# A recommendation tower on one core: dot products sample by sample in strips of the array, layers in another order, the last relus on two engines

## The chip, the cores and the metric

The kernel runs on one core of a Trainium2 chip. The metric is the device time of one execution in microseconds; the median of three runs of the kernel before is 116.97 us (116.58 to 116.97).

## The reference

For 512 samples, 27 embedding rows of 128 numbers are looked up in 27 tables of 1,000 to 125,000 rows. All 351 dot products between two of a sample's 27 vectors, with 16 dense numbers behind them, go through three layers. Everything is float32.

```python
def _tri_indices(num_feas):
    return np.array([i * num_feas + j for j in range(1, num_feas) for i in range(j)], dtype=np.int32)
dot = jnp.einsum('bnd,bmd->bnm', inputs, inputs)
flat = dot.reshape(inputs.shape[0], num_feas * num_feas)
z = flat[:, idx]                       # 351 per sample
h = jnp.concatenate([z, dense_ctx], axis=1)
h = jnp.maximum(h @ W_top1 + b_top1, 0.0)   # 367 -> 512
h = jnp.maximum(h @ W_top2 + b_top2, 0.0)   # 512 -> 256
y = h @ W_top3                              # 256 -> 1
```

## The kernel before

**Vectors.** `vec` holds, for each of the 128 dimensions (partitions), 512 samples with 32 places each, 27 of them used. 11 small tables (8 or 10 chunks of 128 rows) are loaded whole, and their rows are picked by one-hot matmuls: VectorE and ScalarE write `hot` (1 where the sample's id is the row), TensorE multiplies it with the table in two parts, `table_hi` (written by ScalarE) and `table_lo` (by VectorE), 92 chunks in all, 512 columns each. ScalarE copies each table's result from `acc_ps` into `vec`. For the other 16 features GpSimd issues 64 indirect DMAs of 128 rows (8 samples x 16 features) into `raw`. TensorE turns them over, four at a time (a "turn", 32 samples, into `turn_ps`), and ScalarE copies a turn into `vec`.

**Dot products.** The 512 samples are 16 units of 32. A unit ("gram", line 379) is eight matmuls, each for a quad of four samples: 123 columns of `vec` are loaded as weights (four samples in places of 32), 4 x 27 = 108 are streamed, and of the result only the four diagonal blocks of 27 x 27 are used, block s in partitions 32 s and up, columns 27 s and up. The profile shows each float32 matmul as two passes of a load and a matmul, so a unit is 16 of each. `gram_ps` has two buffers; unit u waits until ScalarE (blocks 0 and 1) and VectorE (blocks 2 and 3) have copied unit u - 2 into `dots`. The places between the samples in `vec` are zeroed by VectorE at the start (line 538), since the matmul reads them.

**Layers.** The sample groups have 128, 128, 128, 64 and 64 samples. When a group's units are copied, SyncE writes `dots` to DRAM and loads them back as `pairs` (three DMAs; of the last group one each is issued by SyncE, ScalarE and GpSimd). A tile of 128 samples then has seven layer steps: four of layer 1 (line 418, three matmuls, six passes), two of layer 2 (line 426, eight passes) and layer 3 (line 432, two matmuls with one loaded column). Each result goes to one of three `acc_ps` banks and is read by ScalarE: relu with bias (lines 500, 508), or a copy to `y` (line 513).

**Order.** `plan()` writes one list of steps, and TensorE, ScalarE and VectorE all walk through it in order, each doing its part. Turns 0 to 3 stand behind tables 4, 6, 8 and 9; turn u + 1 stands ahead of unit u. The layers of tile 0 begin behind unit 7, those of tile 1 behind unit 11, in ones and twos, those of tile 2 behind unit 15, those of tile 3 at the end. On ScalarE, the issue of the last group's DMA (line 268) stands behind the last layer 1 relu of tile 2, and in ScalarE's queue everything behind it waits for it. Semaphores are counted: `acc_read` counts the banks that ScalarE has read.

## Time and profile before

| | |
|---|---|
| median of the runs | 116.97 us |
| the profiled execution | 116.64 us |
| its span | 114.6 us |
| TensorE busy | 106.2 us, 93% |
| VectorE, ScalarE, GpSimd busy | 61.1, 67.2, 67.9 us |
| dot products (line 379), passes | 256 |
| turns (line 364), passes | 64 |

The span is what the trace covers; the rest of the execution's time lies around it. "PE" rows are matmuls, whose ends are modelled: a single one shows its latency, and how fast they follow each other is read from groups of them. "PEld" rows are the loads of weights. "Idle" in square brackets is how long the engine had nothing to do ahead of the row, with what ended it.

### The profile page before, as it was taken

To read this page: it belongs to the slowest core of one execution; us is meant where nothing else is said; L and a number is where in the kernel's file an instruction comes from. 1 tells how busy PE (TensorE), PEld (TensorE's weight loads), DVE (VectorE), ACT (ScalarE), POOL (GpSimd) and SP (SyncE) were. 2 spreads that over 40 slices of the span, in tenths; PEclk is the share of its full clock that TensorE was granted. 3 is DMA by queue.
4 is the path that set the end of the run, shared out by engine and by line. 5 is a ranking of instruction groups with operands and counts; after the bars stand their busy time and mean duration, and the time that the engine had idled before them with its cause. 6 is when DMAs were issued, how large, how long until landed. Compare 5 with 4: busy or idle time off the path is not lost.

```text
span 114.6 us, 2007 instructions
## 1 busy us (share of the span) xinstructions
PE 106.2 (93%) x700; PEld 91.5 (80%) x700; DVE 61.1 (53%) x152; ACT 67.2 (59%) x123; POOL 67.9 (59%) x73
## 2 busy tenths in 40 slices
PE   4998999999999999997899997799999999997892
PEld 4966666768778778774899996799979999796790
DVE  5498999999999999992134324022012221120000
ACT  4177999987897783752226646355455554361442
POOL 3487877777777777877767777777776300002000
PEclk9999999999999999999999999999999999999999
DMA  2899785788779899322111543543213514021100
GB/s 67 266 343 402 275 316 209 203 279 249 209 255 304 231 326 247 97 68 64 50 46 46 170 140 109 173 137 109 62 59 89 177 45 142 19 73 40 28 0 6
DMA packets 9206, 17.56 MB, mean 153 GB/s; under 512 B 2744, under 2 KB 4821, under 8 KB 9115
## 3 DMA queue, kind: packets, MB, share of 16 engines
q1 hardware_dynamic: 6846, 12.90, 34.6%
q0 software_dynamic: 2080, 4.23, 12.4%
q10 hardware_dynamic: 270, 0.29, 0.9%
q8 instruction: 6, 0.10, 0.3%
q14 instruction: 4, 0.03, 0.1%
HBM read 15.20 MB, written 2.21 MB: 152 GB/s over the span
## 4 chain that ended last, share of the span: by engine, by line
PE 61%; DMA 13%; DVE 10%; issue 5%; SPq 4%; ACT 2%; ACTq 1%; DVEq 0%
PE gram_ps L379 18%; PE acc_ps L402 12%; PE acc_ps L404 12%; PE acc_ps L418 7%; DVE hot L530 6%; DMA scratch<-dots 6%; DMA table<-in_tables 5%; PE acc_ps L426 5%; PE turn_ps L364 5%; DVE table_lo L521 3%; DMA pairs<-scratch 2%; PE acc_ps L432 2%; SPq L268 1%; ACTq L268 1%; ACT table L508 1%
## 5 line engine op out<-in xcount | busy, mean ns | idle before, releaser
L339 POOL DMA_INDIRECT raw<-in_tables,row_index x64 | 66.4, 1037 | 22.0 <-issue 19.2
L402 PE MATMUL acc_ps<-hot,table_hi 128*128 128x512 f32 x92 | 37.9, 412 | 0.6 <-DVE table_lo L521 0.3
L404 PE MATMUL acc_ps<-hot,table_lo 128*128 128x512 f32 x92 | 36.3, 395 | 0.0
L530 DVE TENSOR_SCALAR hot<-ids_rows,row_number 128x512 fp32r<-128x512 int32 x81 | 35.0, 482 | 0.7 <-DMA ids_rows<-in_pick_ids 0.7
L558 DVE COPY dots<-gram_ps 27x216 f32<-27x216 f32 x32 | 12.2, 380 | 37.1 <-PE gram_ps L379 36.9
L379 PE MATMUL gram_ps<-vec 128*123 128x108 f32 x256 | 29.8, 271 | 1.1 <-issue 1.1
L379 PEld LDWEIGHTS gram_ps<-vec 128*123 128x123 f32 x256 | 28.6, 187 | 1.8 <-issue 1.8
L402 PEld LDWEIGHTS acc_ps<-hot,table_hi 128*128 128x128 f32 x92 | 17.4, 189 | 8.2 <-DVE table_lo L521 4.1
L493 ACT COPY dots<-gram_ps 27x216 f32<-27x216 f32 x32 | 10.5, 329 | 18.2 <-PE gram_ps L379 18.0
L404 PEld LDWEIGHTS acc_ps<-hot,table_lo 128*128 128x128 f32 x92 | 17.5, 190 | 3.3
L521 DVE TENSOR_TENSOR table_lo<-table,table_hi 128x384 fp32r<-128x384 f32 (+2 forms) x33 | 17.3, 525 | 0.5 <-ACT table_hi L447 0.5
L474 ACT COPY vec<-acc_ps 128x512 f32<-128x512 f32 x11 | 12.2, 1107 | 4.1 <-PE acc_ps L404 4.1
L418 PE MATMUL acc_ps<-pairs,w_sb 128*128 128x128 f32 (+2 forms) x96 | 12.3, 277 | 1.5 <-DMA pairs<-scratch 1.5
L418 PEld LDWEIGHTS acc_ps<-pairs,w_sb 128*128 128x128 f32 (+2 forms) x96 | 11.3, 191 | 1.9 <-issue 1.9
L447 ACT CAST table_hi<-table 128x1024 fp32r<-128x1024 f32 (+1 forms) x10 | 11.2, 1116 | 1.9 <-DMA table<-in_tables 1.7
L479 ACT COPY vec<-turn_ps 128x512 f32<-128x512 f32 x16 | 10.2, 636 | 0.7 <-PE turn_ps L364 0.3
L459 ACT ACTIVATE hot<-away 128x512 fp32r<-128x512 f16 x11 | 7.0, 633 | 5.2 <-PE acc_ps L404 5.0
L364 PE MATMUL turn_ps<-identity,raw 128*128 128x128 f32 x64 | 9.7, 273 | 0.0
L268 POOL DMA_DIRECT2D pairs<-scratch x1 | 0.7, 660 | 14.8 <-DMA scratch<-dots 14.8
L500 ACT ACTIVATE table<-acc_ps,b_sb 128x128 f32<-128x128 f32 x16 | 5.9, 367 | 4.8 <-PE acc_ps L418 4.7
L426 PE MATMUL acc_ps<-table,w_sb 128*128 128x128 f32 x64 | 8.5, 280 | 0.0
L364 PEld LDWEIGHTS turn_ps<-identity,raw 128*128 128x128 f32 x64 | 7.6, 142 | 0.8 <-issue 0.2
(21 smaller groups left out, 38.6 us busy)
## 6 DMA issues: line engine op xcount, KB each, us to landing
table<-in_tables SPq DMA_DIRECT2D x8, 512.0 KB, 4.1
ids_rows<-in_pick_ids SPq DMA_DIRECT2D x10, 256.0 KB, 4.0
table<-in_tables SPq DMA_DIRECT2D x2, 640.0 KB, 4.0
scratch<-dots SPq DMA_DIRECT2D x3, 364.5 KB
raw<-in_tables,row_index POOLq DMA_INDIRECT x64, 2.9
scratch<-dots SPq DMA_DIRECT2D x3, 175.5 KB
pairs<-scratch SPq DMA_DIRECT2D x9, 58.5 KB
w_sb<-in_w SPq DMA_DIRECT2D x1, 512.0 KB
```

The costliest lines, as they stand in the source:

```text
L339: pool.indirect_dma_start(raw[:, n, :], None, tables, bass.IndirectOffsetOnAxis(ap=row_index[:, n:n + 1], axis=0))\
L364: last = pe.transpose(turn_ps[:, x, :], raw[:, first + x, :], identity[:, :])
L379: last = pe.matmul(gram_ps[0:QUAD_COLUMNS, u % 2, x, 0:QUAD * FEATURES], quad.rearrange("d s f -> d (s f)")[:, 0:QUAD_COLUMNS], quad[:, :, ...
L402: pe.matmul(bank, table_hi[:, i % SPLITS, c * DIM:(c + 1) * DIM], rows, start=(c == 0), stop=False)
L404: last = pe.matmul(bank, table_lo[:, i % SPLITS, c * DIM:(c + 1) * DIM], rows, start=False, stop=final)
L418: last = pe.matmul(bank[:, 0:P], w1_sb[0:k, c, g * P:(g + 1) * P], pairs[0:k, c, t * P:(t + 1) * P], start=(c == 0), stop=(c == PAIR_CHUNK ...
L426: last = pe.matmul(bank[:, 0:P], w2_sb[:, c, g * P:(g + 1) * P], h1[:, c, :], start=(c == 0), stop=(c == OUT1 - 1))
L447: act.copy(table_hi[:, i % SPLITS, wide(i)], table[:, i % TABLES, wide(i)]).then_inc(hi_made, 1)
L474: act.copy(vec[:, :, t], acc_ps[:, use % ACCS, :]).then_inc(acc_read, 1)
L521: dve.tensor_tensor(table_lo[:, i % SPLITS, a:b], table[:, i % TABLES, a:b], table_hi[:, i % SPLITS, a:b].bitcast(F32), ALU.subtract).then ...
L530: dve.tensor_scalar(hot[:, (CHUNK_FIRST[i] + c) % HOT_SLOTS, :], ids_rows[:, i % IDS_SLOTS, :], row_number[:, kind_of(i), c:c + 1], None, ...
L558: last = dve.tensor_copy(dots_at(s, u), gram_read(s, u))
```

## The change

- **Dot products.** A unit is now 32 matmuls, one for each sample: 27 columns are loaded and 27 streamed. Sample s of a quad writes its block to partitions 32 s and up, columns 0 to 26, so that it uses the strip of 32 array columns that belongs to these partitions. The zeroing of `vec` and its semaphore go.
- **One turn more before the dot products.** Turn 4 stands behind table 10.
- **Layers.** Those of tile 0 stand behind units 8 to 11, two steps each; layer 1 of tile 1 behind units 12 to 14; layers 2 and 3 of tile 1 and all of tile 2 behind unit 15.
- **Table 0.** The first two matmuls with `table_hi` stand ahead of the first with `table_lo`.
- **Last tile.** Two of the four layer 1 relus, one of the two layer 2 relus and the last copy are made by VectorE, counted by a semaphore of their own.

```diff
-TURN_AFTER = (4, 6, 8, 9)
+TURN_AFTER = (4, 6, 8, 9, 10)
...
+LAYER_STEPS = [(1, o) for o in range(OUT1)] + [(2, o) for o in range(OUT2)] + [(3, 0)]
+
+BEHIND_UNIT = {u: [layer(0, *x) for x in LAYER_STEPS[2 * (u - 8):2 * (u - 7)]] for u in range(8, 12)}
+BEHIND_UNIT |= {u: [layer(1, *x) for x in LAYER_STEPS[a:b]] for u, a, b in ((12, 0, 2), (13, 2, 3), (14, 3, 4))}
...
-        if u % 4 == 3 and u >= 7:
-            waiting = layers(u // 4 - 1)
-        if u < UNITS - 1 and waiting:
-            n = 1 if u % 4 == 3 else 2
-            order.extend(waiting[:n])
-            waiting = waiting[n:]
-    order.extend(waiting)
-    order.extend(layers(LAST))
+        order.extend(BEHIND_UNIT.get(u, ()))
+
+    order.extend(layer(1, *x) for x in ((2, 0), (2, 1)))
+    order.extend(layer(2, 1, o) for o in range(OUT1))
+    order.append(layer(1, 3, 0))
+    order.extend(layer(2, 2, o) for o in range(OUT2))
+    order.append(layer(2, 3, 0))
+    order.extend(layer(LAST, *x) for x in LAYER_STEPS)
...
+    by_dve = {layer(LAST, 1, 1), layer(LAST, 1, 3), layer(LAST, 2, 1), layer(LAST, 3, 0)}
...
         def gram_read(s, u):
-            return gram_ps[32 * s:32 * s + FEATURES, u % 2, :, s * FEATURES:(s + 1) * FEATURES]\
+            return gram_ps[32 * s:32 * s + FEATURES, u % 2, :, 0:FEATURES]\
...
-                        first = u * UNIT + x * QUAD
-                        quad = vec[:, first:first + QUAD, :]
-                        last = pe.matmul(gram_ps[0:QUAD_COLUMNS, u % 2, x, 0:QUAD * FEATURES],
-                                         quad.rearrange("d s f -> d (s f)")[:, 0:QUAD_COLUMNS], quad[:, :, 0:FEATURES],
-                                         start=True, stop=True)
+
+                        for s in range(QUAD):
+                            rows = vec[:, u * UNIT + x * QUAD + s, 0:FEATURES]
+                            last = pe.matmul(gram_ps[32 * s:32 * s + FEATURES, u % 2, x, 0:FEATURES], rows, rows,
+                                             start=True, stop=True)
...
+                    early = FIRST_PARTS[0][1] if i == 0 else 0
+                    for c in range(early):
+
+                        if c == 0:
+                            pe.wait_ge(hi_made, 1)
+                        pe.wait_ge(hot_made, c + 1)
+                        pe.matmul(bank, table_hi[:, 0, c * DIM:(c + 1) * DIM], hot[:, c, :], start=(c == 0), stop=False)
...
-            dve.memset(vec.rearrange("d (q s) f -> d q s f", s=QUAD)[:, :, 0:QUAD - 1, FEATURES:], 0.0).then_inc(padded, 1)
...
+                elif step in by_dve:
+                    use = acc_use[step]
+                    dve.wait_ge(acc_done, use + 1)
+                    if kind == "layer3":
+                        dve.tensor_copy(y[:, t * P:(t + 1) * P], acc_ps[0:1, use % ACCS, 0:P]).then_inc(acc_read_dve, 1)
+                    else:
+                        to, bias = (h1[:, g, :], b1_sb) if kind == "layer1" else (h2[:, t % 2, g, :], b2_sb)
+                        dve.tensor_scalar(to, acc_ps[:, use % ACCS, 0:P], bias[:, g:g + 1], 0.0, ALU.add, ALU.max)\
+                           .then_inc(acc_read_dve, 1)
```

TensorE from the end of the one-hot matmuls (line 404, in the changed kernel 425) to unit 4. Line 379 is a unit of the kernel before (eight matmuls each), 364 a turn. Before:

```order
L404 MATMUL acc_ps<-hot,table_lo 128x512
L379 MATMUL gram_ps<-vec 123x108 x24
L364 MATMUL turn_ps<-identity,raw 128x128 x4
L379 MATMUL gram_ps<-vec 123x108 x8
L364 MATMUL turn_ps<-identity,raw 128x128 x4
L379 MATMUL gram_ps<-vec 123x108 x8
```

Now, where line 393 is a unit (32 matmuls each) and 378 a turn:

```order
L425 MATMUL acc_ps<-hot,table_lo 128x512
L378 MATMUL turn_ps<-identity,raw 128x128 x4
L393 MATMUL gram_ps<-vec 27x27 x128
L378 MATMUL turn_ps<-identity,raw 128x128 x4
L393 MATMUL gram_ps<-vec 27x27 x32
```

Turn 4 stood behind three units and now stands ahead of all; the first four units follow each other.

TensorE from turn 15 to the layers of tile 3. Lines 418, 426 and 432 are layers 1, 2 and 3. Before:

```order
L364 MATMUL turn_ps<-identity,raw 128x128 x4
L379 MATMUL gram_ps<-vec 123x108 x8
L426 MATMUL acc_ps<-table,w_sb 128x128 x4
L432 MATMUL acc_ps<-table,w_sb 1x128 x2
L379 MATMUL gram_ps<-vec 123x108 x8
L418 MATMUL acc_ps<-pairs,w_sb 128x128 x12
L426 MATMUL acc_ps<-table,w_sb 128x128 x8
L432 MATMUL acc_ps<-table,w_sb 1x128 x2
L418 MATMUL acc_ps<-pairs,w_sb 128x128 x12
```

Now, with layers 1, 2 and 3 in lines 439, 447 and 453:

```order
L378 MATMUL turn_ps<-identity,raw 128x128 x4
L393 MATMUL gram_ps<-vec 27x27 x32
L439 MATMUL acc_ps<-pairs,w_sb 128x128 x3
L393 MATMUL gram_ps<-vec 27x27 x32
L447 MATMUL acc_ps<-table,w_sb 128x128 x8
L439 MATMUL acc_ps<-pairs,w_sb 128x128 x12
L453 MATMUL acc_ps<-table,w_sb 1x128 x2
L447 MATMUL acc_ps<-table,w_sb 128x128 x8
L453 MATMUL acc_ps<-table,w_sb 1x128 x2
L439 MATMUL acc_ps<-pairs,w_sb 128x128 x12
```

Between the last two units one layer 1 step stands in place of a layer 2 step and layer 3; behind the last unit layer 2 and layer 3 of tile 1 are added to the work of tile 2.

ScalarE around the issue of the last group's DMA (in the changed kernel line 280). Lines 523, 531 and 536 are the relus of layers 1 and 2 and the copy of layer 3, lines 514 the copies of dots. Now:

```order
L514 COPY dots<-gram_ps 27x27x8 x2
L531 ACTIVATE table<-acc_ps,b_sb 128x128 x2
L523 ACTIVATE table<-acc_ps,b_sb 128x128 x4
L280 DMA pairs<-scratch 117x1x64
L536 COPY table<-acc_ps 1x128
L531 ACTIVATE table<-acc_ps,b_sb 128x128 x2
L536 COPY table<-acc_ps 1x128
L523 ACTIVATE table<-acc_ps,b_sb 128x128 x2
L531 ACTIVATE table<-acc_ps,b_sb 128x128
```

The DMA still stands behind the four relus of tile 2; ahead of them the relus of tile 1's layer 2 came in, and behind the DMA its copy.

## Rows read from the trace of the kernel before

**Rows 1.** The page: busy time; granted clock in 40 slices.
```profile
PE 106.2 (93%) x700; PEld 91.5 (80%) x700; DVE 61.1 (53%) x152; ACT 67.2 (59%) x123; POOL 67.9 (59%) x73
...
PEclk9999999999999999999999999999999999999999
```

**Rows 2.** The chain that ended last: start us, us, what; 24 to 100 us.
```profile
24.21 0.49 PE acc_ps L402
...
53.69 1.15 issue
54.84 5.38 PE gram_ps L379 x48
...
60.66 1.72 PE gram_ps L379 x16
...
72.41 0.91 PE acc_ps L418 x6
...
84.54 0.59 PE turn_ps L364 x4
...
94.86 0.44 PE turn_ps L364 x4
...
97.00 0.92 PE acc_ps L426 x8
...
98.75 1.91 PE gram_ps L379 x16
```

**Rows 3.** Groups of instructions: busy us, mean ns; idle before, what ended it.
```profile
L558 DVE COPY dots<-gram_ps 27x216 f32<-27x216 f32 x32 | 12.2, 380 | 37.1 <-PE gram_ps L379 36.9
L379 PEld LDWEIGHTS gram_ps<-vec 128*123 128x123 f32 x256 | 28.6, 187 | 1.8 <-issue 1.8
...
L418 PE MATMUL acc_ps<-pairs,w_sb 128*128 128x128 f32 (+2 forms) x96 | 12.3, 277 | 1.5 <-DMA pairs<-scratch 1.5
```

**Rows 4.** Instructions in order of time around layer 3 of tile 0; durations of line 432.
```profile
84.16 0.38 PE L432 MATMUL acc_ps<-table,w_sb 128*1 128x128 f32 x2
...
84.47 0.42 PEld L364 LDWEIGHTS turn_ps<-identity,raw 128*128 128x128 f32 x4 [0.22 <-issue]
...
L432 PE MATMUL acc_ps<-table,w_sb x16: 269/271/272, 83.6 to 112.5; 128*1 128x128 f32 x16
```

**Rows 5.** Instructions in order of time: the first loads of the dot products.
```profile
54.81 5.23 PEld L379 LDWEIGHTS gram_ps<-vec 128*123 128x123 f32 x48 [1.56 <-issue]
```

**Rows 6.** The gathers: landing of line 339's DMAs; the last one issued; the last pairs.
```profile
DMA to landing us min/median/max: 2.4/2.9/6.6
...
88.86 0.94 POOL L339 DMA_INDIRECT raw<-in_tables,row_index  x1 [0.30 <-issue]
...
pairs<-scratch POOLq DMA_DIRECT2D x1, 29.2 KB, 2.2
```

**Rows 7.** Instructions in order of time behind the last unit.
```profile
100.48 2.86 PE L418 MATMUL acc_ps<-pairs,w_sb 128*128 128x128 f32 x24
...
103.18 2.00 PE L426 MATMUL acc_ps<-table,w_sb 128*128 128x128 f32 x16
103.38 0.37 ACT L500 ACTIVATE table<-acc_ps,b_sb 128x128 f32<-128x128 f32 x1 [0.30 <-PE acc_ps L418]
104.38 1.62 ACTq L268 DMA_DIRECT2D pairs<-scratch  x1
...
106.04 0.62 ACT L508 ACTIVATE table<-acc_ps,b_sb 128x128 f32<-128x128 f32 x2 [2.30 <-PE acc_ps L426]
...
106.55 0.60 PE L432 MATMUL acc_ps<-table,w_sb 128*1 128x128 f32 x4 [1.37 <-ACT table L508]
...
107.16 2.92 PE L418 MATMUL acc_ps<-pairs,w_sb 128*128 128x128 f32 x24
```

**Rows 8.** VectorE at the start: the memset and what follows it.
```profile
1.22 1.66 DVE L538 MEMSET vec<- 128x1920 f32 x1 [1.22 <-PEq L609]
3.71 0.23 DVE L540 CUSTOM_DVE_ANT_0 row_index<-index_in 128x128 uint16<-128x128 uint16 x1 [0.83 <-DMA index_in<-in_index]
```

More of the change, by code:

```diff
@@ L78 @@
 WIDE = FEATURES + STEPS
-QUAD_COLUMNS = (QUAD - 1) * 32 + FEATURES
 PAIR_N = 9
@@ L87, with layer @@
 WEIGHT_LOADS = PAIR_CHUNKS + 4
+def layer(t, n, o):
+    return f"layer{n}", t, o
+LAYER_STEPS = [(1, o) for o in range(OUT1)] + [(2, o) for o in range(OUT2)] + [(3, 0)]
+BEHIND_UNIT = {u: [layer(0, *x) for x in LAYER_STEPS[2 * (u - 8):2 * (u - 7)]] for u in range(8, 12)}
+BEHIND_UNIT |= {u: [layer(1, *x) for x in LAYER_STEPS[a:b]] for u, a, b in ((12, 0, 2), (13, 2, 3), (14, 3, 4))}
 def plan():
     order = []
-    def layers(t):
-        return [("layer1", t, o) for o in range(OUT1)] + [("layer2", t, o) for o in range(OUT2)] + [("layer3", t, 0)]
     turned = 0
@@ L104, in plan @@
             turned += 1
-    waiting = []
     for u in range(UNITS):
@@ L128, in build @@
     acc_use = {s: n for n, s in enumerate(s for s in order if s[0] in ("onehot", "layer1", "layer2", "layer3"))}
+    by_dve = {layer(LAST, 1, 1), layer(LAST, 1, 3), layer(LAST, 2, 1), layer(LAST, 3, 0)}
+    acc_steps = sorted(acc_use, key=acc_use.get)
+    acc_count = {s: sum((x in by_dve) == (s in by_dve) for x in acc_steps[:acc_use[s] + 1]) for s in acc_steps}
     with ExitStack() as ctx:
@@ L203, in build @@
         acc_read = sem("acc_read")
+        acc_read_dve = sem("acc_read_dve")
         gram_done = sem("gram_done")
@@ L208, in build, with wait_read @@
         block = ctx.enter_context(nc.Block())
+        def wait_read(engine, step):
+            engine.wait_ge(acc_read_dve if step in by_dve else acc_read, acc_count[step])
         def wide(i):
@@ L314, in _ @@
                     load_pairs(sp, g, c, pairs_in[GROUPS[g][0] // P])
-            sp.wait_ge(acc_read, acc_use["layer3", LAST, 0] + 1)
+            wait_read(sp, layer(LAST, 3, 0))
+            for t in range(LAST):
+                wait_read(sp, layer(t, 3, 0))
             sp.dma_start(out.rearrange("b o -> o b"), y[:, :]).then_inc(y_out, 16)
@@ L369, in _ @@
                     if u == 0:
-                        pe.wait_ge(padded, 1)
-                        pe.wait_ge(acc_read, acc_use["onehot", PICKED - 1, 0] + 1)
+                        wait_read(pe, ("onehot", PICKED - 1, 0))
                     pe.wait_ge(turn_read, turn_use["turn", u, 0] + 1)
@@ L398, in _ @@
                             pe.wait_ge(last_hot_made, i + 1)
-                        else:
+                        elif c >= early:
                             pe.wait_ge(hot_made, hots_by_dve(i) + c + 1)
                         rows = hot[:, n % HOT_SLOTS, :]
-                        pe.matmul(bank, table_hi[:, i % SPLITS, c * DIM:(c + 1) * DIM], rows,
-                                  start=(c == 0), stop=False)
+                        if c >= early:
+                            pe.matmul(bank, table_hi[:, i % SPLITS, c * DIM:(c + 1) * DIM], rows,
+                                      start=(c == 0), stop=False)
                         last = pe.matmul(bank, table_lo[:, i % SPLITS, c * DIM:(c + 1) * DIM], rows,
@@ L424, in _ @@
                         if g == 0:
-                            pe.wait_ge(acc_read, acc_use["layer1", t, c] + 1)
+                            wait_read(pe, layer(t, 1, c))
                         last = pe.matmul(bank[:, 0:P], w2_sb[:, c, g * P:(g + 1) * P], h1[:, c, :],
@@ L430, in _ @@
                     for c in range(OUT2):
-                        pe.wait_ge(acc_read, acc_use["layer2", t, c] + 1)
+                        wait_read(pe, layer(t, 2, c))
                         last = pe.matmul(bank[0:1, 0:P], w3_sb[:, c:c + 1], h2[:, t % 2, c, :],
@@ L494, in _ @@
                     last.then_inc(gram_read_act, 1)
+                elif step in by_dve:
+                    continue
                 elif kind == "layer1":
@@ L559, in _ @@
                     last.then_inc(gram_read_dve, 1)
+                elif step in by_dve:
+                    use = acc_use[step]
[6 more added lines that the diff above has]
+                           .then_inc(acc_read_dve, 1)
 def pair_rows():
```

3 lines of the change are left out of this document (1 added, 2 removed).

## The prediction

> **What bounds the kernel now.** I read the page's totals first, then the chain that ended last, then single rows of the two stages that the change touches. The totals show TensorE busy for 93% of the span and its granted clock at nine tenths or more in every slice [rows 1]; 2.4 GHz is the upper of its two levels. The chain says where that matters. Up to 24.2 us VectorE is its last link; from there to 53.7 TensorE runs the one-hot matmuls without a gap, waits 1.15 us while ScalarE copies the last table's vectors, and starts the dot products [rows 2]. From 54.84 to 100.5 it is TensorE again: 16 units of dot products at 1.72 us (16 passes of one load and one matmul, 107 ns each), turns at 0.44, layer steps, and a 1.5 us wait for the first tile's pairs, which ends at 72.41 [rows 2, 3]. Behind the last unit the bound changes: dots to DRAM and back, then ScalarE, whose relus stand behind a DMA issue of 1.62 us; TensorE waits 1.37 us for them and starts the last tile at 107.16 [rows 7]. From there to the end it is 7.4 us of matmuls, relus and the output's DMA.
>
> **The dot products.** A quad was one matmul with 123 loaded and 108 streamed columns; now each sample has its own, 27 by 27. In passes: 256 become 1024, 16 per unit become 64. Before, a unit cost 16 x 107 ns = 1.72 us; so the change is even on this part at 1.72 / 64 = 26.8 ns a pass. No row shows a pass this small. The nearest ones: loads of 123 columns come every 107 ns [rows 2, 3], and the layer steps with 128 every 113 (24 in 2.70 us, 100.48 to 103.18) [rows 7]; a pass with one loaded and 128 streamed columns takes 108 (the second of two begins 0.38 less 0.27 us after the first) [rows 4]. All go with the columns, at 0.84 to 0.87 ns for each; with everything in proportion 27 columns take 23 ns. At the upper clock level two clocks for each of 128 streamed columns would be 106.7 ns; that fits the 108, and leaves 1 to 5 ns of these intervals that may be fixed, so 24 to 27.5 ns, an estimate. I take 26: a unit is 64 x 26 = 1.66 us. The bounds from the rows are far wider. Above: a load and its matmul one after the other, 50 ns; or the 31 ns that lie between a first load and its matmul at 54.81 and 54.84 [rows 2, 5], which would make some 33. Below: four strips that work side by side, some 14.
>
> **Changes of the array's layout.** The third layer's matmul (one loaded column) is the only one before that uses a strip of the array, and its rows show what the change of layout costs: two such matmuls start at 84.16, the second 0.11 later at 84.27, and the next, a full-width turn, starts at 84.47; the load had to stand idle for 0.22 [rows 4]. So 0.20 us lie between two starts where 0.11 is usual: 0.1 us a change, as an estimate. In the chain the turn behind it takes 0.59 instead of 0.44, the unit behind it 1.91 instead of 1.72 [rows 2]; bounds 0 and 0.2. Now each unit is such a stretch of strips between full-width turns and layers. Up to turn 15 there are 21 changes (into units 4 to 13, out of units 3 to 13), before there were 2: 19 x 0.1 = 1.9 us. The Trainium skill, TensorEngine Tiling (Array Packing), Key Properties, says that changing the tiling mode, not just the tile, drains the engine. The trace agrees as far as it goes, and if a change of strip drained it too, against that rule, each sample would pay 0.1.
>
> **What goes away or moves before the last gather.** Turn 4 moves from between units 2 and 3 into the 1.15 us in which TensorE waits for ScalarE at 53.69 [rows 2]: minus 0.44. Its rows are there, and ScalarE, idle between the table's copy and the first unit's end 1.72 us after 54.84, has room for the turn's copy. The first layer 1 now comes behind unit 8, not 7. That unit and its turn (2.2 us) fill that wait: minus 1.5, and what is late next is nothing, since the pairs land before 72.4 and unit 8 ends near 73. Of tile 1, one step of layer 1 (0.68) moves behind turn 15 and one of layer 2 (0.92) behind unit 15. The third layer of tile 0 stands behind unit 11, so its wait for a relu goes: its two halves began at 83.6 and 84.16, of which 0.2 are work, 0.3 the wait [rows 4]. Together 3.8 us: turn 15 would come at 94.86 - 3.8 = 91.05, plus 1.9 for layouts, and less 14 x 0.055 = 0.8 for the units: 92.2.
>
> **The gathers then decide.** The last indirect DMA is issued at 88.86, and landing takes 2.9 us in the median, 6.6 at most [rows 6]. So the rows of unit 15 are there at about 91.8, and at the latest when turn 15 ran without a wait, 94.86. I take 92.4. Before, the gathers were hidden by up to 3 us; a faster unit than I assume is not worth more there. From turn 15: 0.44 + 1.66 + 0.68 + 1.66 and three changes of layout make 4.74, and the last unit ends at 97.1 against 100.48.
>
> **The tail.** Behind it stand more steps than before: layer 2 of tile 1 (16 passes, 1.85), layer 1 of tile 2 (2.70), plus 0.1: 101.8. The last relu of tile 2 ends some 0.57 later, as 103.18 and 103.75 did; ScalarE then issues its DMA (the dots have landed, 97.1 + 3.9 = 101.0), 1.62 us, copies tile 1's output (0.25) and makes the relus of layer 2; with 0.51 from the first relu to the third layer and 0.61 to the last tile [rows 7], that tile starts at 102.35 + 1.62 + 0.25 + 0.51 + 0.61 = 105.35. The pairs issued at 102.35 take 2.2 us [rows 6] and are there at 104.6, if they are as quick as the one from GpSimd's queue. So only 1.8 of the 3.4 us are left: queued behind the issue on ScalarE's own queue are the very relus that TensorE wants.
>
> **The relus shared.** In the last tile a relu takes 0.37 on ScalarE and TensorE needs 0.67 for a step, so nothing waited for them; only the very last one is on the path. VectorE copies 216 columns of PSUM in 0.38 [rows 3]; in proportion 128 would take 0.23; I take 0.30, between the two. Worth 0 to 0.1; I take 0.05. The last copy (0.25 on ScalarE) may lose as much.
>
> **The rest.** The memset of 1.66 us ended before the index landed (VectorE idle for 0.83) [rows 8]: nothing. The first two high matmuls earlier are nothing either, since TensorE still waits for VectorE at 24.2 [rows 2]. The copies of dots keep their sizes, the waits of output order change no queue.
>
> **Sum.** 114.6 - 1.8 = 112.8 us of span; with 2.0 around it (116.64 less 114.6) 114.8; the median of the runs was 0.33 above the profiled one: **115.1**, 1.6% faster. Each nanosecond a pass is worth 16 x 64 = 1.02 us once turn 15 waits for TensorE, so it is even at about 27.8 ns, 2 ns above what I take. That is narrow, and it is the argument's weakest place.
>
> **Rivals.**
> Strips side by side: 14 ns a pass, 0.9 us a unit. For it: the passes go to separate columns and outputs, and loads overlap matmuls already: 256 loads of 187 ns each fill just 28.6 us [rows 3]. Against: a sample's two passes share a strip, and no row shows two at a time. TensorE waits for the gathers; turn 15 at 92.0, last unit at 95.2, last tile 8.25 later at 103.45: 3.7 less, 113.2. The Trainium skill, TensorE: Matmul & The Clock Gate, Part 3, has matmuls in separate tiles start about 4 ns apart, which is this case; nothing in the trace of before tests it.
> Slower: a small pass has a fixed price. Place: every unit, between a load and its matmul. At 33 ns it adds 7 x 1.02: 122.2; without overlap, at 50, some 25 us: 140. It decides from 27.8 ns on. For it: the 31 ns of [rows 2, 5], and that nothing under 107 has been sustained. Against: the unit's rows, where loads and matmuls of 107 ns share the same 107. The same page, same part, lets a load overlap a running matmul only when the row group differs, and here it is the same; by that it would be 50 ns. The trace contradicts it at full width: 16 loads of 123 columns and 16 matmuls of 108 fit in one 1.72 us [rows 2].
> No change: passes near 28 ns, or changes of layout at 0.15 and gathers landing at 94: 116.5 to 117.5.
>
> **Chances.** Forecast 0.42, side by side 0.25, fixed price 0.27, no change 0.06. Half a percent, 0.6 us, is about what a measurement of this kernel can tell from no change. Nearly all of the forecast's own range, 114.4 to 116.6, is faster: 0.64 faster, 0.09 same, 0.27 slower. The range for the time is 112.6 to 120; what it leaves out is mostly the far part of the fixed price.
>
> **What would show it.** The rows of the new matmul: 64 in 1.5 to 1.75 us confirm 26 ns, under 1.1 strips side by side, over 1.9 the fixed price. Idle time of the load next to each turn near 0.2 shows the layout's price. A wait of the turn for the gathers near 92 shows that stage's bound. ScalarE's relus behind its DMA, with TensorE waiting for them before the last tile at about 105, shows the tail. I am wrong if units take over 1.8 us, if the clock falls in the unit stage, or if samples in neighbouring strips pay the 0.1 of a layout each.

## The result and the profile after

The changed kernel takes 112.25 us (median of 4 runs, 112.22 to 117.98), the kernel before 116.78 beside it (4 runs, 116.42 to 116.97): ratio 0.9615, 95% interval 0.958 to 0.965. That is 4.5 us less; forecast were 1.9 less (115.1), and the time lies 0.35 us below the low end of the range. The direction was right, the size was not. A run over 1.5% above the fastest of its kernel, as that of 117.98 us, is left out of the ratios and their intervals, here and below, but not of the medians.

First the page of the changed kernel: busy times, busy share of TensorE and its granted clock in 40 slices, the queue that loads instructions, and the engines' shares of the chain.

```profile
span 110.3 us, 3544 instructions
...
PE 94.9 (86%) x1468; PEld 76.5 (69%) x1468; DVE 61.0 (55%) x155; ACT 65.7 (60%) x119; POOL 66.7 (60%) x73
...
PE   4988999999999999999782967699982299999992
...
PEclk9999999999999999999999999999999755999999
...
q8 instruction: 11, 0.18, 0.6%
...
POOL 55%; PE 18%; issue 17%; DMA 7%; DVE 1%; ACT 0%
```

Against [rows 1] TensorE is busy for 94.9 us instead of 106.2 although it runs 1468 matmuls instead of 700. But now it has holes, in its busy row from the 20th slice on, and its granted clock falls towards half in three slices (755). The chain that ended last was TensorE's [rows 2]; now 55% of it is POOL, that is, GpSimd issuing the gathers. The bound has moved.

Next the changed kernel's TensorE, in order of time (start us, us, engine, line, operation, count, [idle before <- what ended it]):

```profile
53.76 0.60 PE L378 MATMUL turn_ps<-identity,raw 128*128 128x128 f32 x4
55.03 1.96 PE L393 MATMUL gram_ps<-vec 128*27 128x27 f32 x128 [0.67 <-ACT vec L495]
...
60.52 0.36 PE L393 MATMUL gram_ps<-vec 128*27 128x27 f32 x21 [1.67 <-issue]
...
67.92 0.54 PE L393 MATMUL gram_ps<-vec 128*27 128x27 f32 x41 [0.75 <-issue]
...
68.97 1.35 PE L393 MATMUL gram_ps<-vec 128*27 128x27 f32 x64
71.01 1.58 PE L439 MATMUL acc_ps<-pairs,w_sb 128*128 128x128 f32 x12 [0.68 <-DMA pairs<-scratch]
72.42 0.60 PE L378 MATMUL turn_ps<-identity,raw 128*128 128x128 f32 x4
72.95 0.87 PE L393 MATMUL gram_ps<-vec 128*27 128x27 f32 x64
...
75.73 0.74 PE L393 MATMUL gram_ps<-vec 128*27 128x27 f32 x64
76.39 2.05 PE L447 MATMUL acc_ps<-table,w_sb 128*128 128x128 f32 x16
...
87.59 1.09 PE L378 MATMUL turn_ps<-identity,raw 128*128 128x128 f32 x4 [4.07 <-DMA raw<-in_tables,row_index]
...
90.94 1.06 PE L378 MATMUL turn_ps<-identity,raw 128*128 128x128 f32 x4
...
94.80 2.05 PE L447 MATMUL acc_ps<-table,w_sb 128*128 128x128 f32 x16
...
102.81 2.94 PE L439 MATMUL acc_ps<-pairs,w_sb 128*128 128x128 f32 x24
```

A unit of 64 small passes holds TensorE from 75.73 to 76.39, 0.66 us, where a unit was 1.72 [rows 2]. That is a unit that nothing interrupts; others took up to 1.35 us (the one at 68.97). A turn that took 0.44 and now takes 0.53 from its start to the next (72.42 to 72.95) carries the change of layout into the unit, some 0.09. Turn 14 waits 4.07 us for the gathers, and behind it a turn costs 1.09 instead of 0.60 us. The changed kernel's waits of TensorE in total (us, times, longest), and the stretch behind that wait (stretch, length, busy of TensorE, of its loads, VectorE, ScalarE and GpSimd, granted clock, DMA share, GB/s):

```profile
PE turn_ps L378 <- DMA raw<-in_tables,row_index: 4.4, 2, 4.1
PE gram_ps L393 <- issue: 3.2, 3, 1.7
```

```profile
87.50:95.00 7.50, 7.41 (x213) 6.46 (x214) 1.52 (x4) 3.29 (x8) 0.97 (x2) 0.60 0.24 73
```

**Where the saving went.** From the first unit to the first step behind the last one it was 54.84 to 100.48 [rows 2, 7], 45.6 us; now it is 55.03 to 94.80, 39.8. Turn 4 (0.44), layer 2 (1.85) and layer 3 (0.53) of tile 1 have left the stretch, which leaves 42.8. Sixteen units save 16 x (1.72 - 0.66) = 17.0; the wait for the first pairs shrank from 1.5 to 0.7, and 22 changes of layout at 0.09 add 2.0: 27.0 expected, 39.8 found. Of the 12.8 us between, 4.4 are waits for gathers, 3.2 the waits put down to issue, 1.2 short waits for VectorE and ScalarE, and some 2.6 the half clock: from 87.59 to 94.80 stand two turns, three units and two layer steps, at the full rows 2 x 0.53 + 3 x 0.66 + 2 x 0.68 + 0.2 = 4.6 us, and they took 7.2. That is 11.4 of 12.8. The sum is rough: the 0.66 already holds the change of layout behind the unit, so some 1 us of the 2.0 stands in it twice, and what is left is rather 2.4 us than 1.4. Two things fill it. The single starts in the trace show seven gaps of 0.09 to 0.28 us between two small matmuls ahead of 87.6 us, 1.4 us in all; two of them, 0.28 and 0.27, are in the unit at 68.97. And ahead of each of the five waits for instructions and VectorE the last matmul still counts as busy for 0.19 us, 0.9 in all. What TensorE waits for in the short gaps no run shows. Behind the stretch, the tail to the last tile is 8.0 us (6.7 before) and from there to the end 7.5 (7.4 before).

### The profile page after: what moved, and what is told of

It is laid out like the page before. It is cut to its first block, busy times and chain, and to the rows that moved or that the text cites. A ratio compares the mean times of both kernels' runs of the same rounds, so it can differ in the third digit from the quotient of the medians.

```text
span 110.3 us, 3544 instructions
## 1 busy us (share of the span) xinstructions
PE 94.9 (86%) x1468; PEld 76.5 (69%) x1468; DVE 61.0 (55%) x155; ACT 65.7 (60%) x119; POOL 66.7 (60%) x73
## 4 chain that ended last, share of the span: by engine, by line
POOL 55%; PE 18%; issue 17%; DMA 7%; DVE 1%; ACT 0%
POOL raw L353 55%; PE acc_ps L439 8%; PE acc_ps L447 5%; DMA raw<-in_tables,row_index 4%; DMA index_in<-in_index 3%; PE gram_ps L393 2%; PE turn_ps L378 2%; PE acc_ps L453 1%; ACT table L531 0%; DVE table L588 0%; DVE table L585 0%; DVE row_index L561 0%
## 5 line engine op out<-in xcount | busy, mean ns | idle before, releaser
L353 POOL DMA_INDIRECT raw<-in_tables,row_index x64 | 65.2, 1018 | 22.2 <-issue 19.2
L423 PE MATMUL acc_ps<-hot,table_hi 128*128 128x512 f32 x90 | 36.7, 408 | 1.3 <-DVE table_lo L544 1.1
L423 PEld LDWEIGHTS acc_ps<-hot,table_hi 128*128 128x128 f32 x90 | 16.9, 188 | 8.8 <-DVE table_lo L544 4.8
L393 PE MATMUL gram_ps<-vec 128*27 128x27 f32 x1024 | 14.1, 197 | 4.8 <-issue 3.2
L393 PEld LDWEIGHTS gram_ps<-vec 128*27 128x27 f32 x1024 | 11.6, 109 | 8.3 <-issue 7.1
L378 PE MATMUL turn_ps<-identity,raw 128*128 128x128 f32 x64 | 10.8, 296 | 5.0 <-DMA raw<-in_tables,row_index 4.4
L439 PE MATMUL acc_ps<-pairs,w_sb 128*128 128x128 f32 (+2 forms) x96 | 13.5, 294 | 0.7 <-DMA pairs<-scratch 0.7
L439 PEld LDWEIGHTS acc_ps<-pairs,w_sb 128*128 128x128 f32 (+2 forms) x96 | 12.2, 203 | 1.2 <-issue 1.0
L523 ACT ACTIVATE table<-acc_ps,b_sb 128x128 f32<-128x128 f32 x14 | 5.1, 367 | 5.1 <-PE acc_ps L439 4.5
L476 ACT ACTIVATE away<-ids_rows,minus_row 128x512 f16<-128x512 int32 x11 | 7.9, 719 | 0.0
```

Source lines behind the costliest of these rows:

```text
L353: pool.indirect_dma_start(raw[:, n, :], None, tables, bass.IndirectOffsetOnAxis(ap=row_index[:, n:n + 1], axis=0))\
L378: last = pe.transpose(turn_ps[:, x, :], raw[:, first + x, :], identity[:, :])
L393: last = pe.matmul(gram_ps[32 * s:32 * s + FEATURES, u % 2, x, 0:FEATURES], rows, rows, start=True, stop=True)
L423: pe.matmul(bank, table_hi[:, i % SPLITS, c * DIM:(c + 1) * DIM], rows, start=(c == 0), stop=False)
L439: last = pe.matmul(bank[:, 0:P], w1_sb[0:k, c, g * P:(g + 1) * P], pairs[0:k, c, t * P:(t + 1) * P], start=(c == 0), stop=(c == PAIR_CHUNK ...
```

## The experiments

The theories: **A**, the four samples of a row of matmuls, in four strips of the array, work side by side, so a pass costs well under 26 ns, and the saving is given back to gathers, clock and issue. **B**, the pass costs about 26 ns, and the time came from the order of the layers. **C**, the strips bring nothing that counts, because the gathers bound the kernel in any case. The texts on record number their own theories; each says what its numbers mean.

**Strip by strip.** The same 64 passes (32 matmuls) of a unit, but all of one strip before the next, so that neighbours in time share a strip.

```diff
-                    for x in range(UNIT_QUADS):
+                    for s in range(QUAD):
-                        for s in range(QUAD):
+                        for x in range(UNIT_QUADS):
```

> The changed kernel with the 32 matmuls of a unit in another order: the eight samples of strip 0 first, then those of strip 1, and so on. Same matmuls, same places. Theory 1, strips side by side: the 6.9 ns between two passes come from four strips that work at once; with the same strip sixteen passes in a row each pass has to wait for the one before, 25 ns or more, so a unit takes 1.6 us instead of 0.6; 16 us more of TensorE in the unit stage, of which the 4.1 us wait for the gathers and some microseconds of other waits take a part: 118 to 124 us. Theory 2, a small matmul is cheap wherever it stands: 0.6 us a unit and 112.2 us as before.

129.07 us (123.3 to 133.5), the kernel before 127.16 on that chip (119.71 to 133.01). The first four kernels ran on a chip where runs of one kernel lay over 10 us apart, so there only rows count. TensorE, strip by strip:

```profile
54.50 6.05 PE L393 MATMUL gram_ps<-vec 128*27 128x27 f32 x256 [0.67 <-ACT vec L495]
60.49 0.66 PE L378 MATMUL turn_ps<-identity,raw 128*128 128x128 f32 x4
61.07 1.69 PE L393 MATMUL gram_ps<-vec 128*27 128x27 f32 x64
62.69 0.66 PE L378 MATMUL turn_ps<-identity,raw 128*128 128x128 f32 x4
```

256 passes in 54.50 to 60.49 are 23.4 ns each, a unit is 1.62 us. The same passes, in the order of the changed kernel, cost 0.66 us a unit where nothing interrupts them; even its first four units, with all their gaps and waits, took 5.78 us (55.03 to 60.81), of which 2.2 are waits. That separates A from B: my 24 to 27.5 ns was the price of a pass behind another in the same strip; in turn over four strips it is about a third (8.6 ns, worked out under "Each small matmul twice").

**Strips alone, order alone, tile 1's layers in the wait, first try.** On the same chip: the kernel before with only its matmuls and the reader of PSUM changed; the changed kernel with the quads of before; and the changed kernel with all seven layer steps of tile 1 between unit 12 and turn 14.

```diff
+                        for s in range(QUAD):
+                            rows = vec[:, u * UNIT + x * QUAD + s, 0:FEATURES]
+                            last = pe.matmul(gram_ps[32 * s:32 * s + FEATURES, u % 2, x, 0:FEATURES], rows, rows,
+                                             start=True, stop=True)
```

(strips alone; order alone is the changed kernel with these lines taken back), and for tile 1's layers:

```diff
-BEHIND_UNIT |= {u: [layer(1, *x) for x in LAYER_STEPS[a:b]] for u, a, b in ((12, 0, 2), (13, 2, 3), (14, 3, 4))}
+BEHIND_UNIT |= {u: [layer(1, *x) for x in LAYER_STEPS[a:b]] for u, a, b in ((12, 0, 7),)}
...
-    order.extend(layer(1, *x) for x in ((2, 0), (2, 1)))
...
-    order.append(layer(1, 3, 0))
```

> The kernel before with only the dot products changed (32 matmuls in strips a unit); old order of the layers, old turns, zeroing kept, all relus on ScalarE. Theory 1, the strips bring most: TensorE still waits for the gathers of unit 14 till 87.5 us, then the old order puts 3.1 us of layer steps between the last units instead of 1.4: last unit 1.7 us later than in the changed kernel, last tile 1 us later: 113.3 us. Theory 2, strips and new order each bring half of the 4.5 us: 114.5 to 115.

> The changed kernel with the dot products of before (quads, 123 by 108 columns, with the zeroing): all other parts of the change kept. By the sum of the prediction without the strips: turn 15 at 94.9 - 3.8 = 91 us, last unit at 96.6, last tile 8.2 later at 104.8, span 112.2, time 114.3 us. There should be no change of layout but around layer 3, no wait for the gathers of unit 14, no fall of the clock. Rival, the new order is worth nothing without faster units: 116.8 us.

> The changed kernel with all seven layer steps of tile 1 behind unit 12, ahead of the turn that waits 4.1 us for its gathers; behind the last units only tile 2 and 3 remain. Theory 1, the wait costs twice, as idle time and by the clock, which fell to half behind it (granted 0.60 from 87.5 to 95 us): with 3.7 us of layers in it the clock stays at full, the last unit ends at about 92.7 instead of 94.9, and the last pairs (7.2 us behind it, at about 100) bound the last tile, which starts at 100 to 101 instead of 102.9: 109.5 to 110.5 us. Theory 2, the gathers and the DMA round alone bound the end, so that neither the clock nor the order matters: 112.2 us.

126.87 us (117.88 to 130.19), 126.5 (116.13 to 129.4) and 131.55 (125.57 to 134.35): inconclusive, all three. A gather's issue on GpSimd, 1018 ns in the mean in the changed kernel's profile, took 1323, 1074 and 1234 here in the profiled executions (130.19, 116.13 and 129.58 us), and the waits for gathers were 18.8, 3.0 and 15.4 us in total against 4.4. They ran again on another chip, with the changed kernel itself.

> The changed kernel once more, as the measure for the others beside it. In the first set of experiments the issue of a gather took 1.25 us on GpSimd in the mean instead of 1.02, so that even the kernel before took 119.7 to 133 us. If gathers are issued in 1.02 us again: 112.2 us, with the wait ahead of turn 14 near 4 us; if they are slow, both kernels end with the last gathers and the difference shrinks towards that of the tails.

> The kernel before with only the dot products in strips, again. Theory 1, the strips bring most and the gathers then bound: 113.3 us. Theory 2, strips and order half each: 114.5 to 115.

> The changed kernel with the quads of before, again. Its one undisturbed execution took 116.13 us and waited 2.7 us for the gathers of unit 14, which landed at 90.9. With gathers as in the changed kernel's trace (87.5): 114.3 us. Rival, the order alone is worth nothing: 116.8.

> All seven layer steps of tile 1 ahead of turn 14, again. If the clock stays up and the wait is filled: last unit at 92.7 us, last tile at 100 to 101, 109.5 to 110.5 us. In the first set TensorE waited 3.6 us ahead of the last tile for ScalarE's relus, which stand behind the DMA issue; if that comes here too, the gain is given back in this wait: 112 us, and the clock falls there.

| kernel, second chip (before: 116.98, 116.13 to 119.23) | us | ratio, 95% interval |
|---|---|---|
| changed | 114.94 (114.22 to 118.64) | 0.983 (0.975 to 0.992) |
| strips alone | 117.02 (113.16 to 117.69) | none; best run 113.16 |
| order alone, quads | 113.95 (113.01 to 114.75) | 0.974 (0.966 to 0.982) |
| tile 1's layers in the wait | 112.25 (111.01 to 113.2) | 0.955 (0.945 to 0.964) |

The order alone brings 2.6%, as much as the whole change did on this chip or more (the intervals overlap), as theory B or C would have it. The waits of TensorE say how; first the changed kernel on this chip, then order alone, then strips alone. The first is the profile of the slowest run (118.64 us, a gather's issue 1119 ns in the mean), so its 10.0 us are more than the median's run waited; order alone is profiled at 113.9 (1026 ns), strips alone at 116.77.

```profile
PE turn_ps L378 <- DMA raw<-in_tables,row_index: 10.0, 5, 4.9
PE gram_ps L393 <- issue: 3.2, 3, 1.4
```

```profile
PE turn_ps L380 <- DMA raw<-in_tables,row_index: 0.7, 1, 0.7
```

```profile
PE gram_ps L379 <- issue: 4.6, 4, 1.4
PE acc_ps L431 <- ACT table L507: 3.6, 1, 3.6
```

With quads TensorE arrives when the gathers do and runs at full clock throughout; its last unit ends at 96.5. With strips it is early and waits, and the stretch behind the longest wait runs at the half clock, as in the first profile (4.4 us of waits at 112.25 us). In the order of before, strips alone, layer 3 of tile 2 waits 3.6 us for relus on ScalarE that stand behind the DMA issue; it was 1.37 with quads [rows 7]. In the changed kernel layers 2 and 3 of tile 1 stand in that place, and this wait is gone. That the order is also what lets strips pay is argued from these rows: the times of strips alone (113.16 to 117.69) give no verdict.

Tile 1's layers in the wait gave 2.7 us more than the changed kernel on the same chip (114.94 less 112.25): each of its four runs lay below each of the other's, and the intervals of the two ratios do not touch. Its TensorE:

```profile
91.95 1.09 PE L376 MATMUL turn_ps<-identity,raw 128*128 128x128 f32 x4 [2.40 <-DMA raw<-in_tables,row_index]
...
101.38 0.80 PE L451 MATMUL acc_ps<-table,w_sb 128*1 128x128 f32 x4 [1.88 <-ACT table L529]
102.11 4.33 PE L437 MATMUL acc_ps<-pairs,w_sb 128*128 128x128 f32 x24
```

Two losses stay: a wait of 2.4 us with a slow turn behind it, and a wait for ScalarE. ScalarE's queue holds the issue of the last pairs, which itself waits for the dots' DMA, ahead of tile 2's relus. The last tile's first layer then takes 4.33 us, where 2.94 is its time at the full clock.

**TensorE kept busy in the wait.** Twenty matmuls of the identity by itself, whose output nothing reads, ahead of turn 14.

```diff
+                        if t == 14:
+                            for _ in range(20):
+                                pe.matmul(turn_ps[:, 0, :], identity[:, :], identity[:, :], start=True, stop=True)
```

> The changed kernel with 20 matmuls of the identity (40 passes, 107 ns each, 4.3 us), whose result nobody reads, ahead of turn 14, where TensorE waits 4 to 5 us for gathers. Nothing else. Theory 1, the fall of the clock behind that wait costs time by itself: the stretch from turn 14 to the last unit takes 5.2 us instead of 7.3, and the time falls by 1.5 to 2 us against the changed kernel, to 0.966 of the kernel before where the changed kernel had 0.983. Theory 2, the slow stretch is hidden behind the next gathers: no change, 0.983.

116.56 us (113.97 to 117.79), ratio 0.977 (0.962 to 0.992): not to be told from the changed kernel's 0.983, so on time inconclusive. The rows are clear:

```profile
87.81 4.63 PE L377 MATMUL turn_ps<-identity 128*128 128x128 f32 x40
92.28 0.60 PE L381 MATMUL turn_ps<-identity,raw 128*128 128x128 f32 x4
...
96.31 0.63 PE L381 MATMUL turn_ps<-identity,raw 128*128 128x128 f32 x4 [1.90 <-DMA raw<-in_tables,row_index]
...
97.53 1.65 PE L442 MATMUL acc_ps<-pairs,w_sb 128*128 128x128 f32 x6
```

The turn runs at the full clock (0.60 instead of 1.09), so there it was the idle engine that cost the clock. But the next gathers then take back 1.90 us: what the clock costs is partly hidden behind them. And behind that wait the clock falls after all: six passes of layer 1 take 1.58 us (97.53 to the unit at 99.11) instead of 0.68. The fall came some 10 us later; it was not prevented.

**Without the second half of the gathers.** Units 8 to 15 use the rows of units 0 to 7 again, so half of the samples' rows are not fetched; strips (changed kernel) and quads (order alone).

```diff
-            for u in range(UNITS):
+            for u in range(8):
...
-                        pe.wait_ge(rows_in[t], 16 * UNIT_GATHERS)
+                        pe.wait_ge(rows_in[t % 8], 16 * UNIT_GATHERS)
-                        first = EXTRA * TILES + t * UNIT_GATHERS
+                        first = EXTRA * TILES + t % 8 * UNIT_GATHERS
```

> The changed kernel with only the gathers of units 0 to 7; units 8 to 15 turn over the rows of units 0 to 7 again, so that their dot products are of the wrong samples. Theory 1, the gathers bound the changed kernel: without them there is no wait ahead of the turns 10 to 15, the last unit ends at 88 us, the last tile starts at 96, 105 to 106 us. Theory 2, the DMA rounds and the layers bound it: 111 to 112.

> The same half of the gathers with the quads of the kernel before and all the rest of the change; units 8 to 15 again take the rows of units 0 to 7. Theory 1: with quads TensorE bounds, and the gathers cost it only 0.7 us, so 113 us, 7 us above the strips with the same gathers. Theory 2, the strips gain nothing even without the gathers: same time as the strips.

Strips 113.24 (108.68 to 120.07, no ratio), quads 112.55 (112.08 to 120.97, ratio 0.959, 0.953 to 0.964); the kernel before took 116.63 to 132.85 there. Best against best that is 3.4 us for the strips, from a single run: a hint, no verdict. The profiles of both (120.07 and 120.97 us) are of executions in which the issue of a gather took 1.8 us in the mean, so that half of the gathers took nearly as long as all; they do not help.

**The wait filled, matmuls for the clock, the relus off ScalarE's queue.** Tile 1's layers behind unit 12, ten identity matmuls ahead of turn 15 and eight ahead of the last tile, and tile 2's relus of layer 2 and its output on VectorE.

```diff
-    by_dve = {layer(LAST, 1, 1), layer(LAST, 1, 3), layer(LAST, 2, 1), layer(LAST, 3, 0)}
+    by_dve = {layer(2, 2, 0), layer(2, 2, 1), layer(2, 3, 0), layer(LAST, 1, 1), layer(LAST, 1, 3), layer(LAST, 2, 1), layer(LAST, 3, 0)}
...
+                        if t == 15:
+                            for _ in range(10):
+                                pe.matmul(turn_ps[:, 0, :], identity[:, :], identity[:, :], start=True, stop=True)
...
+                        if t == LAST:
+                            for _ in range(8):
+                                pe.matmul(turn_ps[:, 0, :], identity[:, :], identity[:, :], start=True, stop=True)
```

> The kernel with all layer steps of tile 1 behind unit 12 (0.955 of before), with three additions: ten matmuls of the identity ahead of turn 15 and eight ahead of the last tile, to keep the clock up, and the relus of layer 2 and the output of tile 2 on VectorE, so that they don't stand behind ScalarE's DMA issue. The trace without them showed 0.6 us lost to the clock from turn 15 to the last unit, a wait of 1.9 us for ScalarE ahead of the last tile, and 1.4 us lost to the clock in the last tile. If all of it is on the path: 109.5 us, 0.935 of before. Rival, the last pairs land 7.2 us behind the last unit whatever ScalarE does: then only the clock's part comes, 110.3 us, 0.943.

110.98 us (110.53 to 123.44), ratio **0.944** (0.937 to 0.952). This is faster than the kernel before; that kernel's nine runs there lay between 116.63 and 132.85, so the size is less sure than the interval says, and the changed kernel did not run beside it. On a further chip it ran again, beside the same kernel with quads in place of strips:

> Tile 1's seven layer steps behind unit 12, ten identity matmuls ahead of turn 15, eight ahead of the last tile, tile 2's second layer relus on VectorE; dot products in strips side by side. Beside it run the same order with quads and the changed kernel with every small matmul issued twice. Theory 1 (the strips are worth something where TensorE has no wait left in the gathers' stretch): about 111, ratio 0.94 to 0.955, and 1 us or more below the one with quads. Theory 2 (the order alone brings it, what strips save is given to the gathers): within 0.5 us of the one with quads.

> The same order and fillers, dot products in quads as before (16 passes of 107 ns a unit, 1.72 us). Units 14 and 15 stand on the path behind the last gathers: 2 x (1.72 - 0.75) = 1.9 us more than with strips, plus whatever units 0 to 13 (14 x 0.9 = 12 us more work) cannot hide in the wait for gathers of 2 to 5 us. Theory 1: 113 to 114, ratio near 0.97, like the quads in the changed order (0.974). Theory 2: 111 to 111.5, ratio 0.95.

Strips 111.67 (110.5 to 114.44), ratio 0.959 (0.949 to 0.968); quads 116.65 (116.21 to 116.97), ratio 1.001 (0.998 to 1.004). Same order, same fillers, same chip: the strips are 5.0 us faster, 4.2%. But the fillers stand in waits that only the strips have. Both expectations for the quads (113 to 114, or 111) were too low, since I left out that with quads the 36 filler passes cost their full 4 us (2.25 ahead of turn 15 and 1.88 ahead of the last tile in its trace). As an estimate, without them the quads would be near 112.5, so that of the 5.0 us some 0.9 at least are the strips' own. This order with quads and no fillers was not run; the best that quads gave was 0.974 (order alone), and strips in this order without fillers had 0.955 beside it. TensorE in the version with strips, with the granted clock of its page, and then with quads:

```profile
89.22 2.50 PE L375 MATMUL turn_ps<-identity 128*128 128x128 f32 x20
91.56 0.60 PE L379 MATMUL turn_ps<-identity,raw 128*128 128x128 f32 x4
92.09 1.52 PE L394 MATMUL gram_ps<-vec 128*27 128x27 f32 x128
93.54 2.94 PE L443 MATMUL acc_ps<-pairs,w_sb 128*128 128x128 f32 x24
...
PEclk9999999999999999999999955799999999999999
```

```profile
96.42 0.60 PE L381 MATMUL turn_ps<-identity,raw 128*128 128x128 f32 x4
96.86 3.59 PE L396 MATMUL gram_ps<-vec 128*123 128x108 f32 x32
100.28 2.86 PE L446 MATMUL acc_ps<-pairs,w_sb 128*128 128x128 f32 x24
```

With quads turn 15 comes at 96.42, 4.9 us later than with strips, and the two units behind it take 3.42 instead of 1.45. Theory C falls, though by less than the 5.0 us suggest: the strips bring time once the waits around them hold work (0.955 against 0.974 on one chip). Theory A stands for the pass and for where the saving went; how much of the changed kernel's own 4.5 us the strips bring and how much the order stays open, since the order alone had as much on the chip where both ran. The clock was not kept throughout either: with strips it fell to half in three slices from 62 to 70 us, ahead of any wait for gathers, behind the units of the first samples and a wait of 1.9 us put down to issue.

**Each small matmul twice.** The changed kernel with every small matmul issued twice into the same output.

```diff
-                        for s in range(QUAD):
+                        for s in range(2 * QUAD):
+                            s %= QUAD
```

> The changed kernel with each of the small matmuls issued twice into the same output (64 more passes a unit, 1024 more in all; the values do not change). The unit should go from 0.75 us to 0.75 + 64 x 7 ns = 1.2 us if a pass is 7 ns in the steady run; 1.5 us if 0.75 us is all passes at 11.7 ns. Theory 1 (TensorE's stalls come with every 256 instructions and one block of 16 KB): eight more 16 KB blocks are fetched, the idle put down to issue ahead of a small matmul grows from 3.2 to 8 us or more, and since units 0 to 13 add 14 x 0.45 = 6.3 us and the stalls some 5, less the 4 us of waiting for gathers, the kernel takes 119 to 121. Theory 2 (the stalls belong to the turns or to something else): issue idle stays near 3 us, and the kernel takes 114 to 116.

136.14 us (134.02 to 137.15), ratio 1.159 (1.143 to 1.175). Much slower than either theory said. Its page and waits:

```profile
q8 instruction: 19, 0.31, 0.9%
```

```profile
PE gram_ps L394 <- issue: 16.0, 11, 2.3
```

and TensorE in the kernel with each one twice:

```profile
71.62 0.38 PE L394 MATMUL gram_ps<-vec 128*27 128x27 f32 x26 [0.89 <-issue]
71.93 0.66 PE L378 MATMUL turn_ps<-identity,raw 128*128 128x128 f32 x4
72.52 1.31 PE L394 MATMUL gram_ps<-vec 128*27 128x27 f32 x97
75.54 0.42 PE L394 MATMUL gram_ps<-vec 128*27 128x27 f32 x31 [1.71 <-issue]
...
95.71 1.27 PE L394 MATMUL gram_ps<-vec 128*27 128x27 f32 x128
96.92 2.05 PE L448 MATMUL acc_ps<-table,w_sb 128*128 128x128 f32 x16
```

128 passes hold the engine for 1.21 us (95.71 to 96.92), 64 for 0.66: a further pass is 0.55 / 64 = 8.6 ns. The instruction queue moved 19 blocks instead of 11 (0.13 MB more, 16 KB each), and the idle put down to issue grew from 3.2 us in 3 waits to 16.0 in 11: eight more blocks, eight more waits. Between two of them lie 26 + 4 + 97 = 127 matmuls with their loads, just under 256 instructions. In both traces each of these waits ended 1.2 to 1.6 us after a packet of the instruction queue had landed (here 74.06 and 77.87 us for the waits that end at 75.54 and 79.19). Strip by strip, with the same 11 blocks but 23.4 ns a pass, TensorE had no such wait. So the waits come with the blocks of instructions, when passes follow each other fast, as the first theory of that text has it; their size (1.5 us in the mean) I had put too low, and the rest of the 24 us more is 16 x 0.55 of passes and, in the stretches where its page shows a clock of 5 or 6 tenths (some 20 us), the half clock; this part I did not add up.

## Why the prediction was wrong

**The small pass: the step that failed.** I took 26 ns (24 to 27.5) and 1.66 us a unit. It is 8.6 ns for a further pass and 0.66 us for a unit that nothing interrupts; the 23.4 ns of strip by strip show that the working was right for the case it described, one strip used over and over. The rows it drew on were all full-width, and in them nothing could lie side by side. I named that rival, put its price at 14 ns (without a working) and gave it 0.25; it should have led. My ground against it, that no row shows two passes at a time, was no evidence, as no row before could. The Trainium skill, TensorE: Matmul & The Clock Gate, Part 3, starts matmuls in separate tiles some 4 ns apart; the runs agree in kind and show 8.6 ns for a load with its matmul. By its rule that a load overlaps only where the row group differs I had priced 50 ns; the 23.4 ns in one strip and row group contradict that.

**The fixed price.** Not there: 33 or 50 ns a pass are excluded by both orders. What I priced as a cost of many passes exists, but in another place: instruction blocks, 3.2 us here, which neither forecast nor rival had. It was foreseeable that four times the matmuls have to be loaded.

**Layout changes.** 0.1 each; measured 0.09 on the turn's row. Right, and a change of strip does not drain the engine, or 64 passes could not take 0.66 us.

**Turn 4 and the first wait.** Right: the turn stands at 53.76, and the unit starts at 55.03, still behind ScalarE's copy. The wait for the first pairs was to go and shrank to 0.68, because TensorE came sooner than I had it.

**The gathers.** The bound was right, the waiting unit and the size of the wait were not. I had turn 15 wait for rows landing at 91.8. It was turn 14 that waited, 4.07 us: the chain puts its last rows' gather at 82.84, 4.62 us to landing, where I had taken the median of 2.9 [rows 6]. Turn 15 came at 90.94, not 92.4; the issues were a microsecond earlier as well (the last at 87.83, against 88.86 [rows 6]); that is 1018 ns an issue against 1037, well within the spread of executions (1017 to 1323). Whether the change has a part in it is not shown.

**The clock.** I listed its fall as a sign of being wrong and gave it no price. It fell, behind the wait of 4.07 us, and the stretch took some 2.6 us more.

**The tail: right by luck.** 8.25 us from the last unit to the last tile were forecast, 8.01 measured, but not by the path that I had. TensorE, then ScalarE of the changed kernel:

```profile
99.99 2.05 PE L447 MATMUL acc_ps<-table,w_sb 128*128 128x128 f32 x16
101.97 0.91 PE L453 MATMUL acc_ps<-table,w_sb 128*1 128x128 f32 x4
```

```profile
99.58 1.47 ACTq L280 DMA_DIRECT2D pairs<-scratch  x1
...
102.08 0.37 ACT L531 ACTIVATE table<-acc_ps,b_sb 128x128 f32<-128x128 f32 x1 [0.48 <-PE acc_ps L447]
```

I had the last tile wait for ScalarE, whose relus stand behind the DMA issue. They do stand there, but the issue was over at 101.05, and the relu that counts waited 0.48 us for TensorE's layer 2, which ran to 102.04. The list of TensorE's waits has none for ScalarE here. What I left out is TensorE's own work: behind layer 1 of tile 2, layer 3 of tile 1 and layer 2 of tile 2 take 2.5 us, slightly longer than the way over ScalarE. Where less of it stands behind the last unit, as with tile 1's layers in the wait, the way over ScalarE does bound (1.88 us).

**The relus shared.** A relu took 0.35 us on VectorE against 0.37 on ScalarE, the last copy 0.28 against 0.25, and the last tile 7.5 us against 7.4: nothing, as near as forecast (0.05).

**The sum.** Side by side, as I had written that rival (turn 15 at 92.0, last unit 95.2, last tile 103.45), came within 1.1 us of the rows (90.94, 94.80, 102.81), and its 113.2 within 1 us of the time. Part of that is luck: its turn 15 was 1.06 us late for the gathers, its way from there to the last unit 0.66 us short for the clock (3.2 against 3.86), and its tail was the one above. It had neither the wait of turn 14 nor that for instructions. That a pass of 8.6 ns instead of 14 was worth little more, since the gathers took it, is argued and was not run.

## What to carry to other kernels

Price an operation from rows that use the engine in the same way: rows in which nothing can overlap say nothing on whether something will, and a rival that only lacks such a row deserves the larger chance. When an engine gets much faster inside a chain that another paces, write down first what it will wait for, how long, what its clock does behind the wait, and what other work could stand there; here, on one chip, that made the difference between 1.7% and 4.5%. When a forecast of one part comes true, look at what the engine waited for before counting it as understood: the tail's 8 us came by another path. And an engine's own instructions are traffic too: where small passes followed each other without a pause, they brought a wait for every 256.

## What the runs showed of the hardware

- Four column strips used in turn gave a load and a matmul every 8.6 ns (27 by 27, float32, 128 rows) where nothing interrupted them; one strip used again and again gave one every 23.4 ns.
- TensorE waited 0.2 to 2.3 us about every 256 instructions while passes followed each other at 8.6 ns; in the changed kernel and with each twice, each time until 1.2 to 1.6 us after a block of 16 KB had landed on the instruction queue. At 23.4 ns a pass there was no such wait. Nor is one shown with quads: what their profiles put down to issue (0.7 us in the changed order) ends 0.1 us behind ScalarE's copy of the last table's vectors, for which the kernels with strips wait as well.
- The issue of a gather took 1017 to 1323 ns in the mean between chips and executions of kernels that issue the same 64. The kernel with tile 1's layers in the wait took 112.78 us with 1029 ns and 129.58 with 1234.
- Behind waits of 1.9 to 4.9 us for gathers TensorE ran at half of its clock for some microseconds (turn 1.09 us, 0.60 at full); with matmuls in the wait the turn behind it did not. But a wait of 2.2 us in the changed kernel's second run did not cost it. In five traces with strips the clock also fell at 61 to 64 us, behind the first units with their short gaps and waits for instructions; with quads and all gathers it stayed full.
- Open: what ends the gaps of 0.09 to 0.28 us between small matmuls, what strips are worth beside quads in an order made for quads, and how large the gain is on a chip with slow gathers, since the changed kernel gave 0.9615 on one and 0.983 on another.
